# One vector scaling per pair, GpSimd adds for every pair, and eight split key tiles in the first layer

### What is the reference?

```python
def _L0(x, adj_matrix, ...):                    # x (8, 2048, 256), 4 heads of 64, CHUNK 256
    q, k, v = ...                               # projections, (B, H, N, Dh)
    scores = einsum('bhnd,bhjcd->bhnjc', q, kc) / sqrt(Dh)
    scores = clip(scores, -10, 10)
    scores = where(mask == 0, -10, scores)
    attn = softmax(scores, axis=-1)             # over the 256 keys of a chunk
    ctx = einsum('bhnjc,bhjcd->bhnd', attn, vc) # summed over the 8 chunks
    out = ctx @ Wo.T + bo + x
    return layernorm(out) * gamma + beta
x = layernorm(x + _L0(x, adj, ...))
x = layernorm(x + _L1(x, W, a, adj))
```

### What was edited?

`SPLIT_TILES` now has the eight even tiles, so every chunk has one split tile and one f32 tile (before, four of eight chunks had two split tiles). `scale` writes every pair straight to the context (first chunk) or to `osb`, and GpSimd adds each of the other seven. The gamma multiplication after the first norm and the shifts -mean*rstd of whole blocks move from VectorE to GpSimd, and some of the norm's steps go to a later slot.

```diff
-    SPLIT_TILES = (0, 2, 3, 4, 6, 7, 8, 10, 11, 12, 13, 14)
+    SPLIT_TILES = (0, 2, 4, 6, 8, 10, 12, 14)
...
         def adds(p):
-            return p // CH * (CH // 2 - 1) + max(p % CH - 2, 0) // 2
+            return p - -(-p // CH)
...
             def rstd(kind, g):
                 pool.wait_ge(ln_mean[kind], g + 1)
-                pool.tensor_scalar(rs[:, 0, :], mv[:, :, 1], EPS, None, ALU.add).then_inc(ln_eps[kind], 1)
+                pool.tensor_scalar(rs[:, 0, :], mv[:, :, 1], EPS, None, ALU.add)
+                pool.tensor_scalar(nmean[:, :], mv[:, :, 0], -1.0, None, ALU.mult).then_inc(ln_eps[kind], 1)
                 pool.wait_ge(ln_eps[kind], g + 1)
                 pool.tensor_tensor(rs[:, 1, :], rs[:, 0, :], mhalf[:, :], ALU.pow).then_inc(ln_rstd[kind], 1)
+                pool.wait_ge(ln_rstd[kind], g + 1)
+                pool.tensor_tensor(nmr[:, :], nmean[:, :], rs[:, 1, :], ALU.mult).then_inc(ln_shift[kind], 1)
...
-                if p % CH > 1 and p % 2 == 1:
+                if p % CH > 0:
                     pool.wait_ge(o_scaled, p + 1)
                     pool.wait_ge(summed, adds(p) + AHEAD)
-                    pool.tensor_tensor(dst, dst, osb[:, p // 2 % OSB, :, :], ALU.add).then_inc(summed, 1)
+                    pool.tensor_tensor(dst, dst, osb[:, p % OSB, :, :], ALU.add).then_inc(summed, 1)
...
             def y_residual(g, h):
-                pool.wait_ge(y_mult, g + 1)
+                pool.wait_ge(ln_done[0], g * 2 + h + 1)
+                pool.tensor_tensor(r1[:, half(h), :], r1[:, half(h), :], bcast(2), ALU.mult).then_inc(y_mult, 1)
+                pool.wait_ge(y_mult, g * 2 + h + 1)
                 pool.wait_ge(res_made, g * 2 + h + 1)
                 pool.tensor_tensor(r1[:, half(h), :], r1[:, half(h), :], x1t[:, half(h), :], ALU.add).then_inc(y_made, 1)
-            pool_first = {9: lambda g: rstd(0, g), 12: lambda g: [y_residual(g, h) for h in range(2)],
+            pool_first = {9: lambda g: rstd(0, g), 12: lambda g: y_residual(g, 0), 13: lambda g: y_residual(g, 1),
                           15: lambda g: rstd(1, g)}
...
             def scale(p):
-                into_ctx = p % CH < 2
-                dst = ctxs[:, :, g * P:(g + 1) * P] if into_ctx else osb[:, p // 2 % OSB, :, :]
+                into_ctx = p % CH == 0
+                dst = ctxs[:, :, g * P:(g + 1) * P] if into_ctx else osb[:, p % OSB, :, :]
...
-                if p % 2 == 0:
-                    if not into_ctx:
-                        dve.wait_ge(summed, adds(p - 2) + AHEAD)
-                    elif n > 0:
-                        dve.wait_ge(cT_psum, n * 2 - 1 + g + AHEAD)
-                    dve.tensor_tensor(dst, o, by_sums, ALU.mult).then_inc(o_scaled, 1)
-                else:
-                    dve.tensor_tensor(o, o, by_sums, ALU.mult).then_inc(o_inplace, 1)
-                    dve.wait_ge(o_inplace, p // 2 + 1)
-                    dve.wait_ge(o_scaled, p)
-                    dve.tensor_tensor(dst, o, dst, ALU.add).then_inc(o_scaled, 1)
+                if not into_ctx:
+                    dve.wait_ge(summed, adds(p - 1) + AHEAD)
+                elif n > 0:
+                    dve.wait_ge(cT_psum, n * 2 - 1 + g + AHEAD)
+                dve.tensor_tensor(dst, o, by_sums, ALU.mult).then_inc(o_scaled, 1)
...
-            def shifts(kind, g):
...
-            def y_gamma(g):
...
-            dve_mix_pre = {6: lambda g: mix_add(g, 0), 7: lambda g: mix_add(g, 1), 10: lambda g: shifts(0, g),
-                           13: lambda g: mix_stats2(g, 2), 14: lambda g: mean(1, g)}
+            dve_mix_pre = {6: lambda g: mix_add(g, 0), 7: lambda g: mix_add(g, 1),
+                           14: lambda g: mix_stats2(g, 2), 15: lambda g: mean(1, g)}
...
             dve_mix_post = {6: lambda g: mix_stats1(g, 0), 7: lambda g: mix_stats1(g, 1), 8: lambda g: mean(0, g),
-                            11: lambda g: y_gamma(g), 12: lambda g: mix_stats2(g, 0, 1), 13: lambda g: mix_stats2(g, 3)}
+                            13: lambda g: mix_stats2(g, 0, 1), 14: lambda g: mix_stats2(g, 3)}
```

More of the change, by code:

```diff
@@ L128, in adj_resnorm_kernel @@
         abq = sb("abq", [P, 2, NT], F32)
+        nmean = sb("nmean", [P, NT], F32)
         nmr = sb("nmr", [P, NT], F32)
@@ L193, in adj_resnorm_kernel @@
         rz_made, o_scaled, summed = sem("rz_made"), sem("o_scaled"), sem("summed")
-        o_inplace = sem("o_inplace")
         cT_psum, cT_hi, cT_split = sem("cT_psum"), sem("cT_hi"), sem("cT_split")
@@ L895, in scale @@
                 dve.wait_ge(rz_made, p + 1)
-                if p == 2:
+                if p == 1:
                     dve.wait_ge(v_split, NB + AHEAD)
-                into_ctx = p % CH < 2
-                dst = ctxs[:, :, g * P:(g + 1) * P] if into_ctx else osb[:, p // 2 % OSB, :, :]
+                into_ctx = p % CH == 0
+                dst = ctxs[:, :, g * P:(g + 1) * P] if into_ctx else osb[:, p % OSB, :, :]
                 dst = dst.rearrange("p t (b d) -> p b t d", b=2)
@@ L936, in shifts_half @@
                 for t in range(NT)[half(h)]:
-                    last = dve.tensor_scalar(nmr[:, t:t + 1], mv[:, t, 0:1], rs[:, 1, t:t + 1], -1.0, ALU.mult, ALU.mult)
-                last.then_inc(ln_shift[kind], 1)
-            def shifts(kind, g):
-                dve.wait_ge(ln_rstd[kind], g + 1)
-                for t in range(NT):
                     last = dve.tensor_scalar(nmr[:, t:t + 1], mv[:, t, 0:1], rs[:, 1, t:t + 1], -1.0, ALU.mult, ALU.mult)
@@ L979, in bo_place @@
                                          ALU.mult, ALU.add).then_inc(bo_made, 1)
-            def y_gamma(g):
-                dve.wait_ge(ln_done[0], (g + 1) * 2)
-                dve.tensor_tensor(r1[:, :, :], r1[:, :, :], rows[:, 2, :].unsqueeze(1).to_broadcast([P, NT, F]),
-                                  ALU.mult).then_inc(y_mult, 1)
             def y_last_gamma(g, h):
@@ L998, in y_last_residual @@
                 for t in range(NT)[half(h)]:
-                    dve.wait_ge(y_mult, NB - 1 + t + 1)
+                    dve.wait_ge(y_mult, (NB - 1) * 2 + t + 1)
                     dve.scalar_tensor_tensor(r1[:, t, :], r1[:, t, :], rs[:, 1, t:t + 1], x1t[:, t, :],
@@ L1030, in attend @@
                         scale(p - LAG - 1)
-                    if n > 1 and u == 0:
-                        shifts(1, n - 2)
                     if not first and u in dve_mix_pre:
@@ L1191, in gat @@
                             mean(2, n - 1)
-                        if j == GLAG + 2:
-                            shifts(2, n - 1)
             xT_rest(0)
@@ L1221, in _ @@
             run_max(0, 0)
-            shifts(1, NB - 2)
             recip(TB // 2 - 1)
```

### Where does the old version spend its time?

One profiled execution on the slowest core, in us unless ns is written; L12 is line 12 of the kernel. 1 busy time (PEld: TensorE's weight loads), 2 busy tenths in 40 slices (PEclk: granted clock), 3 DMA queues, 4 the chain that ended last, 5 costly groups with the idle time before them and its releaser, 6 DMA issues.

```text
span 484.9 us, 12429 instructions; the slowest of 8 cores (482.7 to 484.9 us)
## 1 busy us (share of the span) xinstructions
PE 442.9 (91%) x5261; PEld 318.8 (66%) x5261; DVE 400.5 (83%) x711; ACT 317.7 (66%) x406; POOL 351.3 (72%) x302
## 2 busy tenths in 40 slices
PE   5998999999999989999999999889689999989994
PEld 2564766777776766777666767578346777666783
DVE  2556799999989898989899999988989899795744
ACT  2345867868548858658677647455347877968872
POOL 1252969888898899998899798898836456454573
PEclk9999999999999999999999999999979999999998
DMA  6999500750001024103111010001100000100102
GB/s 164 185 130 129 90 1 7 127 81 10 3 2 45 3 45 79 34 2 67 24 23 46 1 47 1 1 1 45 45 1 0 2 1 2 43 1 1 45 1 88
DMA packets 17255, 19.67 MB, mean 41 GB/s; under 512 B 1328, under 2 KB 15664, under 8 KB 17200
## 3 DMA queue, kind: packets, MB, share of 16 engines
q0 software_dynamic: 7488, 8.39, 12.7%
q1 hardware_dynamic: 9168, 9.97, 7.6%
q10 hardware_dynamic: 544, 0.52, 0.4%
HBM read 23.07 MB, written 2.10 MB: 52 GB/s over the span
## 4 chain that ended last, share of the span: by engine, by line
PE 46%; DVE 28%; ACT 10%; POOL 8%; issue 6%; DMA 1%; POOLq 0%; SPq 0%; DVEq 0%; ACTq 0%
PE R L1382 9%; PE S L1351 9%; DVE probs L881 9%; POOL prest L482 5%; PE S L1303 5%; PE R L1303 4%; DVE R L1065 3%; PE S L1505 3%; PE S L1506 3%; PE S L1507 3%; PE R L1378 3%; ACT probs L648 3%; DVE st L917 3%; DVE probs L1164 2%; PE R L1379 2%
## 5 line engine op out<-in xcount | busy, mean ns | idle before, releaser
L482 POOL TENSOR_TENSOR prest<-probs 128x1024 f16<-128x1024 f32 x96 | 182.6, 1916 | 39.1 <-ACT probs L648 38.8
L648 ACT ACTIVATE probs<-probs,lift 128x1024 f32<-128x1024 f32 x128 | 145.5, 1149 | 80.6 <-DVE probs L881 80.3
L881 DVE SCALAR_TENSOR_TENSOR probs<-S,limit 128x1024 f32<-128x1024 f32 x128 | 151.3, 1215 | 2.1 <-PE S L1351 1.8
L1351 PE MATMUL S<-Q,K 64*128 64x512 f16 x768 | 96.4, 378 | 10.0 <-DVE probs L881 8.8
L1378 PE MATMUL R<-V,probs 128*128 128x65 f16 x768 | 100.8, 194 | 4.1 <-DVE osb L908 1.6
L1378 PEld LDWEIGHTS R<-V,probs 128*128 128x128 bf16 x768 | 83.6, 113 | 29.9 <-issue 18.2
L1379 PE MATMUL R<-V,probs 128*128 128x64 f16 x768 | 100.7, 195 | 0.0
L1380 PE MATMUL R<-V,prest 128*128 128x65 f16 x768 | 99.5, 192 | 0.0
L1382 PE MATMUL R<-V,probs 128*128 128x65 f32 x512 | 89.7, 288 | 0.0
L1382 PEld LDWEIGHTS R<-V,probs 128*128 128x128 f32 x512 | 76.8, 190 | 0.0
L1380 PEld LDWEIGHTS R<-V,prest 128*128 128x128 f16 x768 | 72.4, 99 | 0.0
(11 more groups left out here) (181 smaller groups left out, 779.4 us busy)
## 6 DMA issues: line engine op xcount, KB each, us to landing
limit<-adj POOLq DMA_DIRECT2D x12, 512.0 KB, 11.9
xin<-x SPq DMA_DIRECT2D x4, 512.0 KB, 4.4
Q<-x1t SPq DMA_DIRECT2D x4, 512.0 KB, 2.9
out<-x1t SPq DMA_DIRECT2D x3, 512.0 KB, 2.9
probs<-x SPq DMA_DIRECT2D x2, 512.0 KB, 11.6
Q<-adj POOLq DMA_DIRECT2D x4, 256.0 KB, 4.9
xin<-x SPq DMA_DIRECT2D x2, 256.0 KB, 5.7
x1t<-x SPq DMA_DIRECT2D x1, 512.0 KB, 10.4
```

Source lines behind the costliest of these rows:

```text
L482: pool.tensor_tensor(prest[:, t % SLOTS, :, :], probs[:, t % SLOTS, :, :], pbf[:, t % SLOTS, :, :], ALU.subtract).then_inc(pool_rest_made, 1)
L648: act.activation(probs[:, t % SLOTS, :, :], probs[:, t % SLOTS, :, :], ACT.Exp, scale=1.0 / SC, bias=lift[:, 0:1]).then_inc(exped, 1)
L881: dve.scalar_tensor_tensor(probs[:, t % SLOTS, :, :], S[:, t % 2, :, :], -CLIP, limit[:, tile(t), blk(n)].unsqueeze(1).to_broadcast([P, 2, ...
L1351: last = pe.matmul(S[:, t % 2, e, :], lhsT=K[rows_e, kk, o, m * P:(m + 1) * P], rhs=Q[rows_e, n, qk * FT + o, :], start=(kk, qk) == passes ...
```

### How fast was the old version?

| what | before |
| --- | --- |
| median of 3 runs | 489.07 us (488.34 to 511.91) |
| span of the profiled execution | 484.9 us |
| PE (TensorE matmul) busy | 442.9 us, 91% |
| DVE (VectorE) busy | 400.5 us, 83% |
| POOL (GpSimd) busy | 351.3 us, 72% |
| ACT (ScalarE) busy | 317.7 us, 66% |
| first two-head slots to last, about | 45 to 325 us of the span |
| chain that ended last | PE 46%, DVE 28%, ACT 10%, POOL 8%, issue 6% |

### Faster or slower?

The edit cost 4.7% of the run time.

The changed kernel takes 512.3 us (median of 4 runs, 511.37 to 533.25), the kernel before 488.72 us on the same chip (also 4 runs, 488.34 to 511.91). Its time is 1.0473 of the time before, 95% interval 1.0445 to 1.0502: 23.6 us more. The highest number of each pair is a run in which a die was disturbed; the ratio leaves these out.

The account below looks back on a forecast made before the run. TensorE was taken to bound the first layer: 10.2 us a block added, about 4 us of waiting bought back, so 6 to 7 us more a block, about 25 us over four blocks. Predicted 513 us, range 503 to 523 us.

Parts of the forecast that it names:

- TensorE nearly full before: First layer: of a 70.0 us block of queries, roughly 66 us are TensorE's own work; it waits only some 3.4 us.
- 1.28 us a slot, 41 us in all: Products on TensorE: a mixed slot takes 2.84 us against 1.56 us; 8 slots in each of 4 blocks add 41 us.
- About 25 us net, as TensorE's waiting pays a part: First layer: a block goes from 70.0 to 76 to 77 us, 6 to 7 us more; four blocks make about 25 us.
- What buys the waiting: Relief of GpSimd (8 remainders, 15.4 us a block, mostly given back) and VectorE buys only TensorE's waiting, about 4 us a block.
- About 4 us of waiting in every block: First layer, each block: the waiting TensorE had, about 4 us, is all that relief of other engines can buy.
- nearer the full 10 us: First block of the first layer: it may pay nearly all of the 10.2 us of TensorE work added per block.
- The way to the other side: TensorE's busy time hides idle time that f32 tiles fill, and lighter VectorE shortens slots: about 488 us; within 2% 0.07.

### Why was the prediction right, and where it was off?

**The cause.** TensorE's own work sets the time of the first layer, and the change lengthens it. With four more of sixteen key tiles multiplied in f32, 32 of the 64 two-head slots have a product of 2.84 us in place of 1.56 us, 41 us in all. Swapping the tile list alone, with VectorE's work left as it was, gave 512.51 us, and with GpSimd's remainders kept as well 512.56 us; the changed kernel takes 512.3 us, the same within the noise. Giving those four tiles products of three 16-bit matmuls again (and leaving out their remainder), with VectorE and GpSimd as in the changed kernel, gave 483.07 us.

**TensorE nearly full before.** The forecast took about 66 us of a 70 us block as TensorE's own work. This held: in the changed kernel TensorE has 295.5 us of work in a score phase of 296.6 us; less the 38.4 us added in it (30 slots of 1.28 us) that is 257 us, of 274.3 us before, or 66 us of 70.

**1.28 us a slot, 41 us in all.** This held. Neighbouring slots of the changed kernel run from 215.29 to 218.13 us and from 219.53 to 222.37 us. Within a product the trace shows two matmul records and 0.25 us for each f32 product, against 0.03 us for each 16-bit one, and weight loads of 190 ns in f32 (1,024 loads, two for each f32 product) against 98 to 146 ns in 16 bits. The Trainium skill says in "TensorE: Matmul & The Clock Gate", section "Weight-path perf modes", that the fast weight load is used for 128 weights that aren't FP32; the trace agrees in the direction, 190 against 98 ns. "FP8 and Floating Point Precision" of the Trainium skill, section "TensorE Precision Notes", has true FP32 take four passes through the array; here the trace shows two records. How much of the 0.25 us is the load and how much the multiplication, no run separates.

**About 25 us net, as TensorE's waiting pays a part.** The size held: 23.6 us were measured, so 17.4 of the 41 us did not come as time. In the score phase it is 16.1 of 38.4 us, and 12.1 us of that are gaps of TensorE that closed (13.3 us before, 1.2 us after). The other 4.0 us stand within its busy time, which grew by 34.5 us and not by 38.4. It isn't the clock, which is 1.00 in both phases. It may be waiting that the modelled ends of the matmuls cover: the kernel before has 24 waits of the scores' weight loads for the clip, 17.3 us, and only 16 waits of the matmuls, 8.8 us. No run shows that this is all of it.

**What buys the waiting.** This step of the forecast failed. It had the relief of GpSimd and VectorE buy TensorE's waiting back. With no engine relieved (GpSimd still making all remainders, VectorE still making the second pass) the kernel took 512.56 us, as much as the changed one. TensorE's longer work covered the waits by itself: VectorE and GpSimd, with 64 and 59 us of work a block, left TensorE without work for only 1.4 us in 297 us once its own work came to 74 us a block. The forecast's number did not depend on this, as either way the waiting is gone.

**About 4 us of waiting in every block.** On average this held, block by block it didn't, and it was read from one block. Blocks 0 to 3 gave back 2.8, 3.1, 4.0 and 6.2 us of the f32 work added in them. The first block was to pay nearer the full 10 us; it grew by 6.2 us of the 9.0 us added in it. The last, from its first score to its last, grew only from 66.7 to 69.5 us. It has no adjacency transposes on TensorE, and before the change it had the most time without work, 4.8 us against 2.4 to 3.2 us. The misses are small and of opposite signs; that the sum came out within 2 us owes something to luck.

**The way to the other side.** The forecast's strongest rival was that f32 tiles, which need no remainder, fill idle time of TensorE and the time stays at 488 us. There was such time, but 17.4 us of it at most and not 41.

**What the moved work did.** The moved scaling, adds, gamma and shifts took 21 us off VectorE in the score phase (252.78 to 231.33), and brought nothing: VectorE was then idle for a fifth of it and waited 47.6 us for the f32 products. With the old twelve split tiles the same move cost 26 us (514.82 us): GpSimd was busy for 278.8 of 295.5 us and TensorE without work for 24.7 us. With the move kept, the four tiles multiplied in 16 bits and only their 32 remainders left out, the kernel took 483.07 us, so it was GpSimd's work that cost. The tile list and the move are a pair: the fewer remainders make room on GpSimd for the adds. But they free the two engines that didn't set the time, and pay with the one that did.

### What carries over to other kernels?

Before work is traded from one engine to another, look for the engine whose busy time in that stage is nearest the stage's length; here TensorE had 261 of 274 us, and a trade that adds 41 us to it wins back little more than its idle time. The difference of two neighbouring pieces of the chain, both without a gap (1.56 and 2.84 us), times the count, is the work that such a trade adds (41 us). What comes back of it is about the gaps of TensorE in that stage: 12.1 of 13.3 us of gaps closed here, and 17.4 us came back in all. And where three engines are within 10% of each other, test the halves of a change apart: each half cost 5%, and the whole cost 5%.

### What did the runs show of the hardware?

The kernel with the longest waits of TensorE had the lowest granted clock. With the moved work and twelve split tiles the mean granted clock of a core was 0.960 to 0.971, in the changed kernel 0.990 to 0.997. One such place, in the windows view of the kernel with the moved work and twelve split tiles:

```profile
189.00:198.00 9.00, 5.87 (x100) 4.06 (x95) 5.73 (x7) 5.65 (x8) 8.69 (x10) 1.00 0.01 2
198.30:205.00 6.70, 6.70 (x42) 4.44 (x42) 3.05 (x5) 3.96 (x5) 6.69 (x6) 0.50 0.80 157
```

and in its chain of waits:

```profile
197.27 0.25 PE R L1363 x2
...
199.43 0.48 PE R L1363 x2
...
200.56 0.85 PE R L1410 x4
201.41 2.67 PE S L1332 x12
```

In the 9 us ahead, TensorE worked for 5.87 us and stood twice for about 1.5 us in front of a product. Then, for 6.7 us, the granted clock is 0.50, the lower of the two levels (1.2 GHz), with TensorE busy throughout, and the same work takes nearly double: an f32 product 0.48 us in place of 0.25, the scores of a slot 2.67 us in place of 1.40. The Trainium skill, "TensorE: Matmul & The Clock Gate", section "What's actually happening", describes a gate that sets the clock by how busy the engine has been; the trace agrees in that the fall follows the waits.

A DMA burst lies in the same stretch (157 GB/s). Two other views speak against it as the cause: first a later stretch of the same kernel and core, at the low clock with no DMA traffic, then a burst in the changed kernel, with TensorE full and the clock at 1.00:

```profile
266.70:270.00 3.30, 3.30 (x28) 1.83 (x27) 1.38 (x3) 1.75 (x2) 3.30 (x2) 0.50 0.00 0
201.00:206.00 5.00, 5.00 (x64) 3.76 (x60) 3.58 (x5) 3.77 (x5) 5.00 (x4) 1.00 0.88 161
```

The sum of the waits doesn't tell the clock: the kernel before has 13.3 us without work in its score phase and a granted clock of 1.00 there, while the changed kernel with the four tiles' short products has 6.1 us and 0.99. With TensorE full it held: in 296.63 us of the changed kernel's score phase, with 1.2 us without work, the granted clock was 1.00.
